# Turning V with a DMA transpose of 16-bit halves instead of TensorE, in a cross-attention kernel

### What does this kernel compute?

```python
def _L0_xattn_ref(query, key, value, mask, wq, wk, wv, wo, curr_seq_pos):
    # query: layer-normed x [4, 256, 512]; key = value = ctx [4, 1601, 512]; 32 query heads, 8 key/value heads, width 128
    q = (query @ wq) ...; k = (key @ wk) ...; v = (value @ wv) ...      # one k and one v for 4 query heads
    q = _apply_rope(q, 0); k = _apply_rope(k, 0)
    masked = einsum('bhqd,bhkd->bhqk', q, k) / sqrt(128) + mask
    attn = softmax(masked, axis=-1)
    out = einsum('bhqk,bhkd->bhqd', attn, v)
    return out.transpose(...).reshape(...) @ wo
x = x + _L0_xattn_ref(layernorm(x), ctx, ctx, mask, ...)
x = x + _L0_ffn_ref(layernorm(x), ...)
```

### What does the change do?

V is projected right behind the keys of the next head, between the two halves of the head before, and for the first head ahead of its scores. ScalarE evicts each chunk from PSUM as two planes of 16-bit halves of the words. When all four chunks are there, a DMA stores both planes to DRAM; when that has landed, a DMA transpose of the [256, 1664] 16-bit matrix brings it back with keys on the partitions and the two halves of each word side by side. At the end of the second half ScalarE copies the words into the high part of V, in two pieces of 4 and 9 key tiles, and VectorE subtracts for the low part. The first half of a head has 13 steps instead of 17. The scratch that the program reserves for dynamic DMA descriptors is also set to 1024 bytes.

```diff
-TV, TH = -(-KTILES // 4), KTILES
-TG = TV + 2 * TH
+TH = KTILES
+TG = 2 * TH
+KPAD = KTILES * P
+U16 = mybir.dt.uint16
...
-        vT = sb("a_vT", [P, SKP])
+        vT_halves = sb("a_vT_halves", [P, 2, KPAD], U16)
+        v_words = sb("a_v_words", [P, KTILES, DH])
...
-        VOFF = [TV, 0]
-        STEPS = [v + KTILES for v in VOFF]
+        STEPS = [KTILES, KTILES]
+        V_PARTS = [slice(0, 4), slice(4, KTILES)]
...
@@ sync
+            def turn_v(hg, first=False):
+                sp.wait_ge(vT_done, (hg + 1) * 2 * NCH)
+                sp.dma_start(v_scratch, vT_halves[:, :, :]).then_inc(v_stored, 16)
+                sp.wait_ge(v_stored, 16 * (hg + 1))
+                sp.sem_inc(sp_passed, 1)
+                if not first:
+                    sp.wait_ge(v_lo, hg * len(V_PARTS))
+                    sp.sem_inc(sp_passed, 1)
+                sp.dma_start_transpose(v_words[:, :, :].bitcast(U16), v_scratch.rearrange("d h k -> (d h) k")).then_inc(v_in, 16)
...
                 if kind != "end":
+                    turn_v(hg + 1)
                     sp.wait_ge(s_filled, (2 * hg + 2) * SCH)
                     load_q(nb, ng, 1)
...
@@ scalar
             def high(n, T, t, i):
                 act.wait_ge(t_filled, T + i + 1)
-                bank, j = t_bank[i % RING], i - VOFF[t]
-                if j < -1:
-                    act.activation(v_hl[:, 0, 4 * i:4 * i + 4, :], bank[:, :].rearrange("p (j d) -> p j d", d=DH),
-                                   ACT.Copy).then_inc(t_hi, 1)
...
+                bank, j = t_bank[i % RING], i
+                if j >= RING:
+                    act.wait_ge(pv_done, n * KTILES + j - RING + 1)
+                rows = key_rows(j)
+                act.activation(pT_hl[0:rows, j % RING, 0, :], bank[0:rows, :], ACT.Copy).then_inc(t_hi, 1)
...
-            def values(hg):
+            def values(hg, first=False):
+                if not first:
+                    act.wait_ge(v_stored, 16 * hg)
                 for c, (start, width, _) in enumerate(KCH):
                     act.wait_ge(p_filled, (2 * hg + 1) * NCH + c + 1)
-                    act.activation(vT[:, start:start + width], p_bank[c % 2][:, 0:width], ACT.Copy).then_inc(vT_done, 1)
+                    halves = p_bank[c % 2][:, 0:width].bitcast(U16).rearrange("p (k h) -> p h k", h=2)
+                    for h in range(2):
+                        act.activation(vT_halves[:, h, start:start + width], halves[:, h, :], ACT.Copy).then_inc(vT_done, 1)
+
+            def split_v(hg, first=False):
+                act.wait_ge(v_in, 16 * (hg + 1))
+                if not first:
+                    act.wait_ge(pv_done, 2 * hg * KTILES)
+                for part in V_PARTS:
+                    act.activation(v_hl[:, 0, part, :], v_words[:, part, :], ACT.Copy).then_inc(v_hi, 1)
...
             def head(b, g, hg, kind):
                 T = t_base(hg)
-                values(hg)
                 half(hg * 2, T, 0, True, b + 1 if kind == "next batch" else None)
                 if kind != "end":
-                    keys(hg + 1, T + TV + TH)
-                half(hg * 2 + 1, T + TV + TH, 1, kind != "end", None, done=3 if kind != "end" else 0)
+                    keys(hg + 1, T + TH)
+                    values(hg + 1)
+                half(hg * 2 + 1, T + TH, 1, kind != "end", None, done=2 if kind != "end" else 0)
+                if kind != "end":
+                    split_v(hg + 1)
...
@@ vector
+            def split_v(hg):
+                for i, part in enumerate(V_PARTS):
+                    dve.wait_ge(v_hi, hg * len(V_PARTS) + i + 1)
+                    dve.tensor_tensor(out=v_hl[:, 1, part, :], in0=v_words[:, part, :], in1=v_hl[:, 0, part, :].bitcast(F32),
+                                      op=ALU.subtract).then_inc(v_lo, 1)
...
@@ tensor
             def values(hg):
                 pe.wait_ge(wv_lo, hg + 1)
                 for c, (start, width, _) in enumerate(KCH):
                     if c < 2:
                         pe.wait_ge(k_mul, hg * NCH + c + 3)
                     else:
-                        pe.wait_ge(vT_done, hg * NCH + c - 1)
+                        pe.wait_ge(vT_done, 2 * (hg * NCH + c - 1))
                     project(wv_hl, p_bank[c % 2], start, width)
...
             def fill(n, T, t, i, hg):
...
-                if j < 0:
-                    tiles = range(4 * i, min(4 * i + 4, KTILES))
-                    pe.wait_ge(vT_done, hg * NCH + sum(start < (tiles[-1] + 1) * P for start, _, _ in KCH))
-                    for v in tiles:
-                        rows = key_rows(v)
-                        last = pe.transpose(bank[0:rows, (v % 4) * P:(v % 4 + 1) * P], vT[:, v * P:v * P + rows], ident[:, :])
...
+                if j == 0:
+                    pe.wait_ge(exp_done, (n + 1) * HPG * 2)
+                rows = key_rows(j)
+                for u in range(HPG):
+                    last = pe.transpose(bank[0:rows, u * P:(u + 1) * P], probs[t][:, u, j * P:j * P + rows], ident[:, :])
...
             def half(n, T, t, more, hg, done=0):
...
+                    for part, js in enumerate(V_PARTS):
+                        if t == 0 and j == js.start:
+                            pe.wait_ge(v_lo, hg * len(V_PARTS) + part + 1)
...
             def head(b, g, hg, kind):
                 T = t_base(hg)
-                values(hg)
                 half(hg * 2, T, 0, True, hg)
                 if kind != "end":
-                    keys(hg + 1, b + 1 if kind == "next batch" else b, T + TV + TH)
-                half(hg * 2 + 1, T + TV + TH, 1, kind != "end", hg, done=2 if kind != "end" else 0)
+                    keys(hg + 1, b + 1 if kind == "next batch" else b, T + TH)
+                    values(hg + 1)
+                half(hg * 2 + 1, T + TH, 1, kind != "end", hg, done=2 if kind != "end" else 0)
...
+        v_scratch = nc.dram_tensor("v_scratch", (DH, 2, KPAD), U16, kind="Internal").ap()
```

More of the change, by code:

```diff
@@ L302, in _, with attention_stage @@
                     products(pair * 2 + s, s)
-def attention_stage(nc, sem, ctx_t, mask, wk, wv, cos_k, sin_k, q_scratch, o_scratch, probs_1, w_raw, ctx_first_in, w_in,
+def attention_stage(nc, sem, ctx_t, mask, wk, wv, cos_k, sin_k, q_scratch, o_scratch, v_scratch, probs_1, w_raw, ctx_first_in, w_in,
                     last_q_stored, tables, gate_t, lora_a, gates, a_raw, gates_in, a_in):
@@ L356, in attention_stage @@
         p_filled, vT_done = sem("a_p_filled"), sem("a_vT_done")
+        v_stored, v_in, v_hi, v_lo = sem("a_v_stored"), sem("a_v_in"), sem("a_v_hi"), sem("a_v_lo")
+        vpad_set = sem("a_vpad_set")
         k_mul, k_sum, k_hi, k_lo = sem("a_k_mul"), sem("a_k_sum"), sem("a_k_hi"), sem("a_k_lo")
@@ L362, in attention_stage @@
         pv_done, o_done = sem("a_pv_done"), sem("a_o_done")
-        dve_passed, pool_passed = sem("a_dve_passed"), sem("a_pool_passed")
+        dve_passed, pool_passed, sp_passed = sem("a_dve_passed"), sem("a_pool_passed"), sem("a_sp_passed")
         o_stored = [sem(f"a_o_stored{t}") for t in range(QT)]
@@ L447, in prologue @@
                 load_mask(0, 1)
+                sp.wait_ge(vpad_set, 1)
+                turn_v(0, first=True)
             def head(b, g, hg, kind):
@@ L521, in prologue @@
                 pool.memset(ctxT_hl[:, :, :, SK:SKP].bitcast(F32), 0.0).then_inc(pad_set, 1)
+                pool.memset(vT_halves[:, :, SKP:KPAD], 0).then_inc(vpad_set, 1)
                 keys_lo(0)
@@ L584, in half @@
                             exps(n + 1, 1 - t, u, part)
-                    if next_b is not None and i < PIECES:
-                        context(next_b, i)
+                    if next_b is not None:
+                        for q in range(i * PIECES // STEPS[t], (i + 1) * PIECES // STEPS[t]):
+                            context(next_b, q)
                 if more:
@@ L598, in keys @@
                     act.activation(kT_hl[:, 0, start:start + width], rot[:, c % 2, 0:width], ACT.Copy).then_inc(k_hi, 1)
-                    if c == NCH - 2 and T is not None:
-                        high(hg * 2 - 1, T, 1, 2)
-            def values(hg):
+            def values(hg, first=False):
+                if not first:
+                    act.wait_ge(v_stored, 16 * hg)
                 for c, (start, width, _) in enumerate(KCH):
                     act.wait_ge(p_filled, (2 * hg + 1) * NCH + c + 1)
-                    act.activation(vT[:, start:start + width], p_bank[c % 2][:, 0:width], ACT.Copy).then_inc(vT_done, 1)
+                    halves = p_bank[c % 2][:, 0:width].bitcast(U16).rearrange("p (k h) -> p h k", h=2)
[7 more added lines that the diff above has]
+                    act.activation(v_hl[:, 0, part, :], v_words[:, part, :], ACT.Copy).then_inc(v_hi, 1)
             def prologue():
@@ L614, in prologue @@
                 keys(0)
+                values(0, first=True)
                 for u in range(HPG):
@@ L617, in prologue @@
                         exps(0, 0, u, part)
```

(37 more changed lines are left out.)

### Where does the old version spend its time?

The page is one execution under the profiler, slowest core; times in us unless marked ns, Lnnn a source line. Parts: engine busy times, 40 slices in busy tenths (PEclk is TensorE's granted clock), DMA queues, the critical chain, the costliest instruction groups (busy, mean ns, idle before and its releaser), DMA issues. The chain is left out here.

```text
span 2673.2 us, 47010 instructions
## 1 busy us (share of the span) xinstructions
PE 2595.9 (97%) x14224; PEld 2299.0 (86%) x14224; DVE 1931.6 (72%) x4621; ACT 1417.8 (53%) x2615; POOL 437.9 (16%) x430
## 2 busy tenths in 40 slices
PE   7886999999999999999999999999999999999999
PEld 6675899999988999999889999998899999987886
DVE  8998777777776777777767777777777777774334
ACT  2223655555565555555655555556555555553211
POOL 4553111111131111111301111113111111100002
PEclk9998999999999999999999999999999999999999
DMA  5455000000031000000310000003100000006410
GB/s 210 165 220 198 25 31 31 31 31 31 31 106 33 32 31 31 31 31 31 106 33 32 31 31 31 31 31 105 33 32 31 31 31 31 31 24 216 172 63 32
DMA packets 101576, 166.83 MB, mean 62 GB/s; under 512 B 6113, under 2 KB 55265, under 8 KB 101505
## 3 DMA queue, kind: packets, MB, share of 16 engines
q1 hardware_dynamic: 101504, 165.92, 18.0%
HBM read 113.47 MB, written 52.43 MB: 62 GB/s over the span
## 5 line engine op out<-in xcount | busy, mean ns | idle before, releaser
L779 PE MATMUL a_s<-a_kT_hl,a_qT_hl 128*128 128x400 f32 (+1 forms) x3072 | 783.6, 368 | 8.5 <-DVE a_chunk_max L638 4.4
L824 PE MATMUL a_o<-a_pT_hl,a_v_hl 128*128 128x512 f32 (+1 forms) x2496 | 720.0, 399 | 1.8 <-DVE a_pT_hl L658 0.7
L569 ACT ACTIVATE a_pT_hl<-a_t 128x512 fp32r<-128x512 f32 (+1 forms) x832 | 487.3, 594 | 281.2 <-PE a_t L799 258.9
L658 DVE TENSOR_TENSOR a_pT_hl<-a_t,a_pT_hl 128x512 fp32r<-128x512 f32 (+1 forms) x832 | 567.3, 685 | 50.5 <-ACT a_pT_hl L569 43.5
L779 PEld LDWEIGHTS a_s<-a_kT_hl,a_qT_hl 128*128 128x128 f32 x3072 | 510.9, 190 | 33.1 <-DVE a_chunk_max L638 19.0
L824 PEld LDWEIGHTS a_o<-a_pT_hl,a_v_hl 128*128 128x128 f32 (+1 forms) x2496 | 458.0, 188 | 61.8 <-DVE a_pT_hl L658 21.1
L638 DVE CUSTOM_DVE_ANT_0 probs<-a_s,a_mask 128x400 f32<-128x400 f32 (+2 forms) x512 | 291.3, 569 | 68.5 <-PE a_s L779 66.5
L638 DVE CUSTOM_DVE_ANT_0 a_probs<-a_s,a_mask 128x400 f32<-128x400 f32 (+2 forms) x512 | 290.2, 572 | 61.9 <-PE a_s L779 53.2
L746 PE MATMUL a_p<-a_ctxT_hl,a_wk_hl 128*128 128x400 f32 (+1 forms) x1536 | 297.1, 349 | 16.5 <-DVE a_ctxT_hl L721 16.5
L746 PEld LDWEIGHTS a_p<-a_ctxT_hl,a_wk_hl 128*128 128x128 f32 x1536 | 279.0, 190 | 23.4 <-issue 17.1
L746 PE MATMUL a_p<-a_ctxT_hl,a_wv_hl 128*128 128x400 f32 (+1 forms) x1536 | 287.8, 346 | 7.0 <-issue 7.0
(11 more groups left out here) (107 smaller groups left out, 2403.2 us busy)
## 6 DMA issues: line engine op xcount, KB each, us to landing
a_qT_hl<-q_scratch SPq DMA_DIRECT2D x64, 512.0 KB, 3.5
q_scratch<-q_out SPq DMA_DIRECT2D x7, 4096.0 KB, 12.4
o_scratch<-a_oT SPq DMA_DIRECT2D x64, 256.0 KB, 2.0
p_o_raw<-o_scratch SPq DMA_DIRECT2D x8, 2048.0 KB, 12.1
q_w_raw<-in_L_xattn_wq SPq DMA_DIRECT2D x8, 1024.0 KB, 13.9
w_raw<-in_L_xattn_wk SPq DMA_DIRECT2D x32, 256.0 KB, 2.9
w_raw<-in_L_xattn_wv SPq DMA_DIRECT2D x32, 256.0 KB, 2.8
p_w_raw<-in_L_xattn_wo SPq DMA_DIRECT2D x8, 1024.0 KB, 5.7
```

Source lines behind the costliest of these rows:

```text
L569: act.activation(pT_hl[0:rows, j % RING, 0, :], bank[0:rows, :], ACT.Copy).then_inc(t_hi, 1)
L658: dve.tensor_tensor(out=dst, in0=src, in1=high.bitcast(F32), op=ALU.subtract).then_inc(t_lo, 1)
L779: last = pe.matmul(s_bank[k % 2][:, 0:width], qT_hl[:, t, a, u * P:(u + 1) * P], kT_hl[:, b, start:start + width], start=i == 0, stop=i == 2)
L824: last = pe.matmul(o_bank[:, :], v_hl[0:rows, a, j, :], pT_hl[0:rows, j % RING, b, :], start=j == 0 and p == 0, stop=j == KTILES - 1 and p ...
```

### How long did it take before?

| what | value |
|---|---|
| time, median of 3 | 2675.01 us (2674.85 to 2677.46) |
| span of the profiled execution | 2673.2 us |
| TensorE (PE) busy | 2595.9 us, 97% |
| its weight loads (PEld) | 2299.0 us, 86% |
| VectorE (DVE) busy | 1931.6 us, 72% |
| ScalarE (ACT) busy | 1417.8 us, 53% |
| GpSimd (POOL) busy | 437.9 us, 16% |
| granted TensorE clock, mean of 1200 to 1267 us | 1.00 |

### What was predicted before the run?

The prediction took attention as bound by TensorE, 97% busy. Added waits of 143 us less 65 us removed gave about +75 us: 2750 us, 8 in 10 between 2695 and 2860, slower 0.90.

### Faster or slower?

The kernel now needs 5.7% more time.

| | before | after |
|---|---|---|
| time, median of 4 | 2676.02 us (2674.85 to 2677.46) | 2829.26 us (2826.88 to 2830.98) |
| span of the profiled execution | 2673.2 us | 2825.0 us |
| mean granted TensorE clock over it | 0.991 | 0.966 |
| an ordinary head, from its key projection to the next | 67.3 us | 70.95 us, every third one 72.9 us |

The change makes the kernel slower: ratio 1.0573, 95% interval 1.056 to 1.0587, about 153 us. The forecast was 2750 us, 75 us slower; the time lies within its range of 2695 to 2860 us, but the loss is twice the forecast one.

The account below looks back on a forecast made before the run.

Parts of the forecast that it names:

- The exponentials: Where two heads meet, the first probability turn must wait for the last exponential, of which the value projection hid 2.5 us.
- The split: Ahead of a head's first product, V's copy on ScalarE (2.0 us) and subtraction on VectorE (1.3 us more) expose about 1.6 us.
- The rotary multiplies: The first value chunks now wait behind rotary multiplies, 0.5 us per head.
- The waits in sum: New TensorE waits of about 4.6 us per head, 31 times: 143 us.
- What the change takes away: 13 transposes per head leave TensorE, about 1.7 us, about 55 us in all, with some 10 us more of waits around them.
- The clock: TensorE's clock: the forecast gave no term for a change of it.
- The DMA route: Store and DMA transpose of V take some 14 us, hidden under a second half of about 24 us; a slow transpose adds several us per head.

### Why the direction was right and the loss twice the forecast one

**Main cause.** Where the second half of a head meets the first half of the next, the kernel before projected V for 9 us, and behind that work the last exponentials ended unseen. The change takes the projection away from there and puts the split of V there in its place. TensorE now waits 2.35 us per head for the last exponential, and then the first product waits 1.49 us for the split, or runs slowly ahead of it. With the last score chunk two steps earlier, so that the exponentials end in time, the kernel took 2762.9 instead of 2829.3 us; with V split only for the first head it took 2779.1 us; with both 2722.4 us. So with the exponentials ended in time and the split left out, 107 us go, and of the loss of 153 us 48 us are left. Those 153 us are already net of what the removed turns give back.

**The exponentials.** The forecast read off that the first value matmul stood 2.5 us ahead of the end of the last exponential and took that as the new wait, 31 times. After the change TensorE waits 2.35 us there, 31 times, 73.0 us in all. This step held.

**The split.** The forecast had ScalarE copy V ahead of the first eviction in 2.0 us, VectorE subtract for 1.3 us more, and 1.6 us of both exposed. ScalarE took 1.67 us, and VectorE ended 1.31 us behind it. Where the clock stayed up, the wait is 1.49 us, and heads without the split are 1.5 us shorter. This step held, a little too large on ScalarE: three evictions of 512 columns in 1.58 us, from which the forecast worked, give 1.7 us for V.

**The rotary multiplies.** The forecast gave 0.5 us per head for value chunks that wait for them; it is 0.6 us, 19.9 us in all.

**The waits in sum.** 2.35 + 1.49 + 0.64 us and 0.4 us for a score chunk (12.8 us in all), which the forecast did not have, make 4.9 us per head, 152 us over 31 heads; the forecast had 4.6 us and 143 us. This half of the sum held to 9 us. The 1.49 us is the wait at the full clock; in most heads slow turns stand in its place.

**What the change takes away: the first step that failed.** The forecast took 1.7 us per head for 13 turns from a row in which twelve of them fill 1.48 us (1.6 us by that row), and added 10 us for waits around them, 65 us in all. But that row ends with the modelled end of the last matmul, behind the start of the next work. In the trace before, the twelve turns start at 2378.19 us and the next group follows at 2379.42 us:

```profile
2379.42 0.80 PE L779 MATMUL a_s<-a_kT_hl,a_qT_hl 128*128 128x402 f32 x3
```

That is 1.23 us for twelve. With every V turn issued twice, the kernel before took only 35 us more, 1.05 us per head. That run adds turns and does not remove them, so it bounds the gain and does not measure it. The lengths of an ordinary head say more: 67.3 us before and 4.9 us of new waits make 72.2 us, and 70.95 us were measured, so the removed turns gave back about 1.25 us per head, 40 us over 32 heads, and not 65. In these rows the short waits around the V turns are ScalarE's, VectorE's and the weight loads'; TensorE's matmuls have none. This step makes 25 us of the miss.

**The clock: the second step that failed, by omission.** The forecast held TensorE's clock for given. Its own row of the one place where two halves met without work between them said otherwise: behind 1.74 us of idle time, twelve turns filled 2.79 us, where they fill about 1.5 us at the full clock. After the change the granted clock reads 0.54 behind such a wait. By the mean clocks, (1 - 0.966) x 2 x 2825 = 192 us ran at the lower level, before (1 - 0.991) x 2 x 2673 = 48 us. Little of those 144 us more is paid: in most heads the slow stretch lies where the first product waits for the split anyway. In about every third head it lasts far beyond the first product, at a granted clock of 0.50 over the 3.6 us behind it, and these heads are 1.95 us longer. With the gap filled by 16 turns of no use, the kernel took 2808.1 us: the fallen clock costs 21 us. The Trainium skill, page "TensorE: Matmul & The Clock Gate", section "HAM oscillation — how this bites in real kernels", sets the extra time of such stretches at half their length; by that rule an estimate for the 144 us is 72 us. The run shows 21 us, and the measurement decides: a slow stretch costs nothing here where TensorE would otherwise have waited for the split.

**The ends: not in the forecast.** V of the first head is now projected ahead of the first scores. There TensorE waits 6.4 us for the split value weights, then 3.1 us for the exponentials, and the first key projection for a next head starts 9 us later (313.1 against 304.1 us):

```profile
260.14 11.16 PE L777 MATMUL a_p<-a_ctxT_hl,a_wv_hl 128*128 128x402 f32 x48 [6.43 <-POOL a_wv_hl L519]
...
287.14 1.53 PE L824 MATMUL a_t<-a_ident,a_probs 128*128 128x128 f32 x12 [3.06 <-ACT a_probs L567]
```

At the three changes of batch, two heads take about 150 us together, before about 139 us: some 14 us in all beyond the ordinary loss, or 4 to 5 us each. At the first of them the trace after shows:

```profile
817.15 8.38 PE L777 MATMUL a_p<-a_ctxT_hl,a_wk_hl 128*128 128x402 f32 x36 [2.21 <-POOL a_ctxT_hl L526]
...
863.60 1.53 PE L824 MATMUL a_t<-a_ident,a_probs 128*128 128x128 f32 x12 [2.35 <-ACT a_probs L567]
...
869.59 1.29 DVE L679 TENSOR_TENSOR a_pT_hl<-a_t,a_pT_hl 128x512 fp32r<-128x512 f32 x2 [3.07 <-issue]
870.34 1.65 PE L851 MATMUL a_o<-a_pT_hl,a_v_hl 128*128 128x512 f32 x3 [4.65 <-DVE a_pT_hl L679]
```

The key projection waits 2.2 us for the split context of the next batch, at all three changes. Behind the first two, VectorE stands idle for 3.07 and 2.83 us without a releaser that the profile shows, and the first product comes 6.7 and 6.5 us behind the first turn instead of 3.57 us. These waits add up to about 12.7 us; no run took one of them away, so they are read and not tested.

**The sum.** The forecast missed 78 us. Turns that gave back less than assumed make 25 us, waits per head 9, the clock 21, the first head 9 and the changes of batch 14: 78 us. Some 3 us of this are counted both under the clock and under the changes of batch, whose excess was 11 us with the gap filled. The smaller descriptor scratch was not tried by itself.

**The DMA route.** The forecast took 14 us for the store and the transposing transfer together and held them hidden under a second half of 24 us. They land in 3.4 and 5.5 us. With both left out behind the first head the kernel took 2830.7 us, the same. The range was made long on its upper side for a slow transfer, which did not come; that the measured 2829 us still lies within it is luck. The Trainium skill, page "Advanced Engine Details and Errata", section "X-Bar Transpose (TRN2)", says that such DMAs are as fast as regular ones. The trace agrees as far as loads go: the 832 KB came back turned in 5.5 us, beside 5.9 us for a plain load of 800.5 KB. The plain store of the same 832 KB landed in 3.4 us.

### What carries over to other kernels?

Before moving a block of matmuls, look in the timeline at what ends while it runs: the block is also cover, and the work that it covered is exposed in full where the block leaves. Price what is taken off a pipelined engine by the distance between starts and not by a row's busy time, and issue it twice in a run to bound it. Where the change leaves the engine waiting, read the granted clock behind the wait too, and ask whether the slow work that follows is on the path before charging for it.

### What was not expected of the hardware?

An idle stretch of 2.35 us in TensorE was followed by the lower clock level within the next 3.6 us in 29 of 31 heads (granted clock 0.54 in one of them), and with V's split left out, behind the same idle stretch, in only 16 of 31. Ahead of the first turns of the first head, 3.06 us of waiting were followed by twelve turns in 1.53 us, the full rate. A turn of 128 by 128 in float32 costs 0.106 us from start to start at the full clock while its row shows 0.27 us. Sixteen turns of no use in the gap, 1.91 us of them, keep the clock up in ordinary heads and save 21 us of 2829 us.
